# Ternary FFN weights made inside a selective-scan loop: whole pieces of 512 columns in SBUF against halves of 256 columns in PSUM

## What was changed

The piece is handled in two halves of 256 columns, in two PSUM banks (`bank_p` and `bank_q`). Each half gets two matmuls: one of the magnitudes with the ones (the sums), one of the magnitudes with the identity (the words), side by side in one bank. VectorE then has four instructions for each half: scale, one comparison of the magnitude, product with the sign, product with the scale; the words stay in PSUM up to the last one. ScalarE makes the sign in place of the bf16 copy. ScalarE's slots move from 9 and 10 to 13 and 14, TensorE's from 20 to 18 and 20, VectorE's from 20, 24 and 28 to 18 and 20, where they stand directly behind the scans. TensorE's use of `bank_p` at slot 20 waits for the first half. The constants are rounded at the start. In the tail the second Bitnet weight's last comparison moves ahead of the last tile's output in the ternary FFN, and the third weight's magnitude and scale move from the FFN to the attention.

```diff
     N, PER = 512, KD * HID // 512
-    ACT_AT, PE_AT, DVE_HIGH_AT, DVE_LOW_AT, DVE_SCALE_AT, POOL_AT = (9, 10), 20, 20, 24, 28, (6, 8)
+    H = N // 2
+    ACT_AT, PE_AT, DVE_AT, POOL_AT = (13, 14), (18, 20), (18, 20), (6, 8)
...
     def act(self, act, nc, k, m):
         if m == self.ACT_AT[0]:
...
             act.wait_ge(self.w_in[k % 2], 16 * (k // 2 + 1))
             if k:
 
                 act.wait_ge(self.w_ready, k)
             nc.scalar.activation(self.mag, self.w[:, k % 2], ACT.Abs).then_inc(self.mag_ready, 1)
         if m == self.ACT_AT[1]:
-            nc.scalar.activation(self.wb, self.w[:, k % 2], ACT.Copy).then_inc(self.rounded, 1)
+            nc.scalar.activation(self.sign, self.w[:, k % 2], ACT.Sign).then_inc(self.rounded, 1)
 
     def pe(self, pe, nc, k, m):
-        if m == self.PE_AT:
-            pe.wait_ge(self.mag_ready, k + 1)
-            pe.wait_ge(self.rounded, 1)
-            pe.wait_ge(self.zgated, 4 * k + 4)
-            nc.tensor.matmul(self.bank[:], self.ones_bd[:], self.mag, start=True, stop=True).then_inc(self.summed, 1)
+        for i in range(2):
+            if m == self.PE_AT[i]:
+                cut = self.mag[:, i * self.H:(i + 1) * self.H]
+                if i == 0:
+                    pe.wait_ge(self.mag_ready, k + 1)
+                    pe.wait_ge(self.rounded, 2)
+                    if k + 1 < NG:
+                        pe.wait_ge(self.dt_copied, k + 2)
+                    else:
+                        pe.wait_ge(self.duT_copied, 4 * k + 3)
+                else:
+                    pe.wait_ge(self.zgated, 4 * k + 4)
+                nc.tensor.matmul(self.banks[i][:, 0:self.H], self.ones_bd[:], cut, start=True, stop=True)
+                nc.tensor.matmul(self.banks[i][:, self.H:], self.ident_h[:], cut, start=True, stop=True).then_inc(self.summed, 1)
 
     def dve(self, dve, nc, k, m):
-        if m == self.DVE_HIGH_AT:
-            dve.wait_ge(self.summed, k + 1)
-            nc.vector.tensor_scalar(self.tsc, self.bank[:], 1.0 / 64.0, 1e-8, ALU.mult, ALU.max).then_inc(self.scale_ready, 1)
-
-            dve.wait_ge(self.scale_ready, k + 1)
-            dve.wait_ge(self.rounded, k + 2)
-            if k:
-                dve.wait_ge(self.diff_ready, k)
-            nc.vector.scalar_tensor_tensor(self.high, self.tsc, 257.0 / 512.0, self.wb, ALU.mult, ALU.is_lt).then_inc(self.high_ready, 1)
-        if m == self.DVE_LOW_AT:
-            nc.vector.scalar_tensor_tensor(self.low, self.tsc, -257.0 / 512.0, self.wb, ALU.mult, ALU.is_gt).then_inc(self.low_ready, 1)
-        if m == self.DVE_SCALE_AT:
-            dve.wait_ge(self.high_ready, k + 1)
-            dve.wait_ge(self.low_ready, k + 1)
-            nc.vector.tensor_tensor(self.high, self.high, self.low, ALU.subtract).then_inc(self.value_ready, 1)
-            dve.wait_ge(self.value_ready, k + 1)
-            nc.vector.tensor_tensor(self.high, self.high, self.tsc, ALU.mult).then_inc(self.tern_ready, 1)
+        for i in range(2):
+            if m == self.DVE_AT[i]:
+                done, cut = 2 * k + i, slice(i * self.H, (i + 1) * self.H)
+                sums, words = self.banks[i][:, 0:self.H], self.banks[i][:, self.H:]
+                dve.wait_ge(self.summed, done + 1)
+                if done:
+                    dve.wait_ge(self.value_ready, done)
+                nc.vector.tensor_scalar(self.scale[:], sums, 1.0 / 64.0, 1e-8, ALU.mult, ALU.max).then_inc(self.scale_ready, 1)
+
+                dve.wait_ge(self.scale_ready, done + 1)
+                nc.vector.scalar_tensor_tensor(words, self.scale[:], 257.0 / 512.0, words, ALU.mult, ALU.is_lt).then_inc(self.beyond_ready, 1)
+                dve.wait_ge(self.beyond_ready, done + 1)
+                dve.wait_ge(self.rounded, k + 3)
+                nc.vector.tensor_tensor(words, words, self.sign[:, cut], ALU.mult).then_inc(self.signed, 1)
+                dve.wait_ge(self.signed, done + 1)
+                if k:
+                    dve.wait_ge(self.diff_ready, k)
+                nc.vector.tensor_tensor(self.value[:, cut], words, self.scale[:], ALU.mult).then_inc(self.value_ready, 1)
...
@@ Mamba loop, TensorE, slot 20
                         if c == 0:
                             pe.wait_ge(dt_copied, g + 1)
+                            if g:
+                                pe.wait_ge(ternary.value_ready, 2 * g - 1)
...
@@ Mamba loop, VectorE
                         if 0 <= j < NG and m % 2 == 0:
                             scan(s)
                             scan(s + 1)
+                        if 0 <= j < NG:
+                            ternary.dve(dve, nc, j, m)
                         for c in range(CI):
...
                             pre_piece(g, m)
-                        if 0 <= j < NG:
-                            ternary.dve(dve, nc, j, m)
...
@@ TernaryFFN, VectorE
             if output:
                 q, par = output
+                if q == 2:
+                    bit.quant_below(dve, 1)
+                if q == 3:
+                    bit.quant_above(dve, 1)
...
-                if q == 2:
-                    bit.quant_below(dve, 1)
         skewed(dve, NT, 4, work)
-        bit.quant_above(dve, 1)
-        bit.quant_scale(dve, 2, a[0])
...
@@ Attention, TensorE
                 if i == 0:
 
-                    pe.wait_ge(bit.scaled, 3)
+                    pe.wait_ge(bit.scaled, 2)
...
+                if i == 1:
+                    bit.quant_pe(pe, 2, po)
...
@@ Attention, ScalarE and VectorE
+            if rot and rot[0] == 0:
+                bit.quant_act(act, 2)
...
+            if rot and rot[0] == 2:
+                bit.quant_scale(dve, 2, po)
```

More of the change, by code:

```diff
@@ L106, in __init__ @@
         self.w = sb("tern_w", [P, 2, self.N])
-        words = sb("tern_words", [P, 5, self.N], BF16)
-        self.mag, self.wb, self.tsc, self.high, self.low = [words[:, i] for i in range(5)]
+        words = sb("tern_words", [P, 3, self.N], BF16)
+        self.mag, self.sign, self.value = [words[:, i] for i in range(3)]
         self.diff = words[:, 0:2].rearrange("p i n -> p (i n)").bitcast(F32)
[L110 to L115, removed]
+        self.ones_f = self.w[:, 1, 0:P]
+        self.ones_bd, self.ident_h = sb("tern_ones", [P, P], BF16), sb("tern_ident", [P, P], BF16)
+        self.scale = sb("tern_scale", [P, self.H], BF16)
+        (self.ones_in, w0_in, w1_in, self.rounded, self.mag_ready, self.summed, self.scale_ready, self.beyond_ready, self.signed,
+         self.value_ready, self.diff_ready, self.w_ready, w0_stored, w1_stored) = sem(
+            "ones_in w0_in w1_in rounded mag_ready summed scale_ready beyond_ready signed "
+            "value_ready diff_ready w_ready w0_stored w1_stored")
         self.w_in, self.stored = (w0_in, w1_in), (w0_stored, w1_stored)
@@ L122, in load @@
     def load(self, sp, k):
+        if k == 1:
+            sp.wait_ge(self.rounded, 1)
         if k >= 2:
@@ L129, in store, with round_constants @@
         sp.dma_start(self.part(self.dsts, k), self.w[:, k % 2]).then_inc(self.stored[k % 2], 16)
+    def round_constants(self, act, nc, ident):
+        act.wait_ge(self.ones_in, 16)
+        nc.scalar.activation(self.ones_bd[:], self.ones_f, ACT.Copy).then_inc(self.rounded, 1)
+        nc.scalar.activation(self.ident_h[:], ident, ACT.Copy).then_inc(self.rounded, 1)
     def act(self, act, nc, k, m):
         if m == self.ACT_AT[0]:
-            if k == 0:
-                act.wait_ge(self.ones_in, 16)
-                nc.scalar.activation(self.ones_bd[:], self.ones_f, ACT.Copy).then_inc(self.rounded, 1)
             act.wait_ge(self.w_in[k % 2], 16 * (k // 2 + 1))
@@ L170, in pool @@
     def pool(self, pool, nc, k, m):
         if m == self.POOL_AT[0]:
-            pool.wait_ge(self.tern_ready, k + 1)
-            nc.gpsimd.tensor_tensor(self.diff, self.high, self.w[:, k % 2], ALU.subtract).then_inc(self.diff_ready, 1)
+            pool.wait_ge(self.value_ready, 2 * k + 2)
+            nc.gpsimd.tensor_tensor(self.diff, self.value, self.w[:, k % 2], ALU.subtract).then_inc(self.diff_ready, 1)
         if m == self.POOL_AT[1]:
@@ L264, in mamba @@
         ternary = TernaryPieces(lambda names: make("p", names), sb, io, w_dram)
-        ternary.bank, ternary.zgated = bank_q, zgated
+        ternary.banks, ternary.dt_copied, ternary.duT_copied, ternary.zgated = (bank_p, bank_q), dt_copied, duT_copied, zgated
         PE_IN, ACT_IN, DVE_CONV, ACT_TANH, DVE_U = (0, 4, 6, 10), (1, 5, 7, 11), (1, 5, 7, 11), (2, 6, 8, 12), (2, 6, 8, 12)
@@ L320, in _ @@
                 sp.dma_start(ternary.ones_f, io["ones_bd"]).then_inc(ternary.ones_in, 16)
-                for k in range(2):
-                    ternary.load(sp, k)
+                ternary.load(sp, 0)
                 def c_quad(g, nq):
@@ L339, in _ @@
                         ternary.store(sp, j - 1)
-                    if 1 <= j < NG - 1:
+                    if 0 <= j < NG - 1:
                         ternary.load(sp, j + 1)
@@ L437, in turn_back @@
```

(19 more changed lines are left out.)

## What the kernel has to compute

```python
def _ternary_weight(w, group_size):          # 64
    wb = w.astype(jnp.bfloat16)
    wg = wb.reshape(-1, group_size)
    scale = jnp.clip(jnp.mean(jnp.abs(wg), axis=-1, keepdims=True), 1e-08, None)
    q = jnp.clip(jnp.round(wg / scale), -1.0, 1.0)
    qs = (q * scale).reshape(w.shape).astype(w.dtype)
    return w + jax.lax.stop_gradient(qs - w)
```

```python
def _quant_weight(w):
    scale = jnp.mean(jnp.abs(w)) + EPS
    wq = jnp.clip(jnp.round(w / scale), -1.0, 1.0)
    return (wq, scale)
```

## Baseline

| what | value |
|---|---|
| median of three runs | 1202.58 us |
| profiled execution, its own time | 1204.41 us |
| its span (slowest core; the eight span 1189.2 to 1202.6) | 1202.6 us |
| busy share of the span: PE, DVE, POOL, ACT | 84%, 80%, 70%, 56% |
| busy in one loop stretch of 110 us (510 to 620): PE, DVE, POOL, ACT | 103.82, 100.71, 97.48, 75.49 us |
| granted TensorE clock in that stretch | 1.00 of full speed |
| ScalarE idle before the magnitude (L140) until GpSimd's last write of the piece before (L176) | 50.9 us in all, 7 times |
| VectorE idle before the convolution (L927) until ScalarE's `m_hv` (L681) | 11.3 us in all, 15 times |

### Its profile

How to read it: one execution, slowest core, us unless ns; L and a number is a source line. 1 busy time by engine, 2 the same in 40 slices (tenths; PEclk the granted TensorE clock), 3 DMA queues, 4 the chain that set the end, 5 groups by cost and what they waited for, 6 DMA issues and landing times. The chain is left out here.

```text
span 1202.6 us, 17442 instructions; the slowest of 8 cores (1189.2 to 1202.6 us)
## 1 busy us (share of the span) xinstructions
PE 1010.4 (84%) x6754; PEld 747.4 (62%) x6754; DVE 961.8 (80%) x959; ACT 677.3 (56%) x1113; POOL 846.5 (70%) x493
## 2 busy tenths in 40 slices
PE   4589979989998999899989989998999758878124
PEld 1256657767776776677667767776776536746112
DVE  4198899889989998998899799989979424545886
ACT  2775675687649756865785678559654114212223
POOL 0386799789879987998799789879997502311610
PEclk9788999999999999999999999999998958977566
DMA  5400050025012201410140013002200143000000
GB/s 139 141 1 1 19 176 1 1 89 158 1 34 91 89 1 37 141 37 1 37 175 1 16 61 136 19 3 91 85 10 1 44 130 126 36 1 2 0 0 18
DMA packets 39603, 64.61 MB, mean 54 GB/s; under 512 B 21600, under 2 KB 28512, under 8 KB 34784
## 3 DMA queue, kind: packets, MB, share of 16 engines
q1 hardware_dynamic: 39520, 63.49, 16.7%
HBM read 59.54 MB, written 3.93 MB: 53 GB/s over the span
## 5 line engine op out<-in xcount | busy, mean ns | idle before, releaser
L818 POOL TENSOR_TENSOR m_h<-m_h,m_c_b 128x1024 f32<-128x1024 f32 x256 | 604.9, 2387 | 103.9 <-DVE m_h L906 103.9
L906 DVE TENSOR_TENSOR_SCAN m_h<-m_dA,m_bu 128x1024 f32<-128x1024 f32 x256 | 571.8, 2271 | 29.2 <-PE m_bu L399 16.7
L657 ACT ACTIVATE m_dA<-m_delta,m_a_neg 128x504 f32<-128x504 f32 x512 | 334.7, 707 | 46.9 <-DVE m_h L906 46.9
L399 PE MATMUL m_bu<-m_diag,m_duT 64*128 64x256 f32 x2048 | 277.9, 403 | 53.4 <-DVE m_h L906 51.8
L420 PEld LDWEIGHTS m_y<-m_ident,m_h 128*128 128x128 f32 x2048 | 235.1, 144 | 80.0 <-issue 62.8
L420 PE MATMUL m_y<-m_ident,m_h 128*128 128x128 f32 x2048 | 277.5, 280 | 0.0
L399 PEld LDWEIGHTS m_bu<-m_diag,m_duT 64*128 64x128 f32 x2048 | 187.1, 190 | 114.5 <-DVE m_h L906 68.8
L837 POOL TENSOR_TENSOR m_diag<-m_ident,m_bT 128x1024 f32<-128x1024 f32 x32 | 65.4, 2044 | 19.3 <-ACT m_bT L701 19.3
L480 PE MATMUL m_bank_q<-m_w_in,m_xg 128*128 128x128 f32 x512 | 63.3, 277 | 1.8 <-DVE m_sz L955 1.8
L480 PEld LDWEIGHTS m_bank_q<-m_w_in,m_xg 128*128 128x128 f32 x512 | 60.2, 193 | 2.6 <-DVE m_sz L955 2.3
L564 PE MATMUL m_bank_q<-m_w_out,m_sz 128*128 128x256 f32 x256 | 60.4, 380 | 1.6 <-DVE m_xtok L964 0.9
(11 more groups left out here) (296 smaller groups left out, 1370.1 us busy)
## 6 DMA issues: line engine op xcount, KB each, us to landing
m_c_b<-c_scr SPq DMA_DIRECT2D x32, 1024.0 KB, 5.1
m_xg<-in_xT SPq DMA_DIRECT2D x32, 128.0 KB, 2.9
m_xtok<-in_x SPq DMA_DIRECT2D x8, 512.0 KB, 6.1
m_cg<-in_cT SPq DMA_DIRECT2D x8, 512.0 KB, 4.2
w_ternary<-m_tern_w SPq DMA_DIRECT2D x8, 256.0 KB, 3.2
t_w<-w_ternary SPq DMA_DIRECT2D x2, 1024.0 KB, 11.1
m_w_in<-in_w_in SPq DMA_DIRECT2D x2, 512.0 KB, 5.3
m_tern_w<-in_w_fc SPq DMA_DIRECT2D x4, 256.0 KB, 3.8
```

What stands on the lines that cost most here:

```text
L399: last = nc.tensor.matmul(out, duT[rows, k % 3, tau, :], diag[rows, (4 * j + nq) % DIAG_RING, tau], start=True, stop=True)
L657: nc.scalar.activation(dA[:, block_no % DA_RING, :, n, :, 1:], by_tile(delta[:, k % DELTA_RING, :])[:, :, :, 1:], ACT.Exp, scale=a_neg[:, ...
L818: nc.gpsimd.tensor_tensor(h[:, s % H_RING], h[:, s % H_RING], c_b[:, nq].rearrange("p n (h b t) -> p h b n t", h=2, t=P)[:, half], ALU.mul ...
L906: nc.vector.tensor_tensor_scan(h[:, s % H_RING].rearrange("p b n t -> p (b n t)"), dA[:, block_no % DA_RING, half * 2:half * 2 + 2].rearra ...
```

## Timing with the edit

Faster: a run takes 2.7% less time than it did.

The kernel after takes 1171.93 us (median; the lowest run 1171.61), against 1201.93 us before (four runs by then). The ratio is 0.9727, with a 95% interval of 0.9685 to 0.9769: about 30 us less. It is 1197.1 us before (118 cores) and 1166.4 us after (28 cores).

A forecast was written before the change was run, and what follows sets the result against it. In the loop TensorE and VectorE were taken to hold each other in step, both nearly full. The terms 25 - 2 + 2 + 2 = 27 us off gave 1176 us, between 1163 and 1190.

The forecast's parts named there:

- ScalarE's later slots: In the loop: the magnitude's later slot frees ScalarE of 50.9 us of waiting; at most 11.3 us can count, 2 taken.
- the tail: Between FFN and attention: the 2.26 us comparison leaves the chain, against some tenths for the scale put into attention; 2 us.
- VectorE's work: In the loop: five instructions of 7.8 us a group become eight of 3.3 us, 4.5 us less, 36 us in all.
- Why the old instructions were long: In the loop: VectorE's two slow instructions (2.42 and 2.47 us) have both inputs in SBUF and end when GpSimd's instruction ends.
- The loop's share of the end: In the loop: 25 us of TensorE's idle time, less 2 for added matmuls, plus 2 for ScalarE's later slot.
- half of TensorE's 49.6 us of waiting for scans: In the loop: a faster VectorE can give back TensorE's idle time for the scans; half is taken, 25 us.
- the added matmuls: In the loop: TensorE gets three short matmuls more a group, about 0.3 us; 2 us subtracted in all.
- Slot 18 as the danger: In the loop: VectorE waits at slot 18 for late matmuls, losing 3 to 4 us a group; time then about 1200 us.

## Looking back

### Why the prediction was right, and where its steps were off

The time came out as forecast, 1171.93 against 1176 us, faster, within the range. Two terms of the sum were mis-sized (ScalarE's later slots and the tail, 2 us each), and most of the loop's gain was put down to one cause where two are needed. That the sum came so near is in part luck: the short instructions by themselves gave 7.6 us where 23 were put down to them, and the rest came only together with the slots.

The main cause of the 30 us: in the loop VectorE no longer waits for GpSimd inside its instructions, and ScalarE no longer waits at slot 9 for GpSimd's last write of the piece before. With both, and the tail unchanged, the loop gives 22 to 24 us; alone they give 7.6 and 4.5. The tail gives the other 7 us, because TensorE no longer waits for the third Bitnet weight's scale before attention.

**VectorE's work: right.** Forecast: five instructions of 7.8 us a group become eight of 3.3 us, 36 us in all. In the traces VectorE's part of the piece fell from 61.3 to 27.2 us, and its busy time in the whole span from 961.8 to 928.4.

**Why the old instructions were long: right, and now shown.** The forecast said that the two longest ones end when GpSimd's instruction ends. They did not work that long, they waited. The timelines of GpSimd and VectorE in the kernel before, one group (start, length; x2 is two products in a row):

```profile
498.88 4.87 POOL L818 TENSOR_TENSOR m_h<-m_h,m_c_b 128x1024 f32<-128x1024 f32 x2
...
500.31 1.21 DVE L166 TENSOR_TENSOR m_tern_words<-m_tern_words 128x512 bf16<-128x512 bf16 x1
501.56 2.47 DVE L168 TENSOR_TENSOR m_tern_words<-m_tern_words 128x512 bf16<-128x512 bf16 x1
```

GpSimd's second product ends at 503.75 and VectorE's L168 at 504.03; the first product ends at about 501.3 (an estimate: half of the 4.87 us) and L166 at 501.52, though the forecast did not count L166 among them. In the last group L166 took 0.53 us, against a median of 1.20: it began at 934.43, and GpSimd's product ended at about 934.8 (estimated in the same way). The profile books this wait as busy time of the instruction, so no list of waits shows it. The page "SBUF — State Buffer" of the Trainium skill, section "Who interferes with whom", says that a VectorE instruction with two SBUF inputs contends with a GpSimd instruction that reads SBUF, and that one with at most one SBUF input, outside the two-port modes, does not. The traces agree: with only the comparison's and the sign product's results put back into SBUF, the sign product took up to 1.94 us; with one input in PSUM it takes 0.432 us each time. That kernel lost 25.9 us of core mean (mean span of the cores with a granted clock of at least 0.915) against the kernel after, all of the loop's gain. Up to 16.1 us of them came by way of TensorE, which waited for the bank until VectorE's last instruction although the comparison is the last to read it there, so the instructions' own share of the loss is not shown.

**The loop's share of the end: right in size, incomplete in cause.** Forecast: half of TensorE's 49.6 us of waiting for scans, 25 us, less 2 for the added matmuls, and 2 us for ScalarE's later slots. Measured: with the loop's changes alone the core mean fell by 22.2 us; TensorE's wait fell by 17.3, to 32.3 us in the kernel after. The half was a choice, not worked out, and what was measured is about a third. The rest of the loop's gain shows as less busy time of TensorE (823.8 us before and 815.9 after, from the first scan to the last), and its cause stays open; the ends of matmuls are modelled in the profile. The 2 us for the added matmuls were not measured by a run. And the slots are no side term. The core mean (over all executions of a kernel) is, with the tail as after:

| loop | ScalarE at 9, 10 | ScalarE at 13, 14 |
|---|---|---|
| VectorE's five long instructions | 1190.3 | 1185.8 (worked out: 1192.6 - 6.8) |
| four short ones a half, words in PSUM, at slots 18 and 20 | 1182.7 | 1166.4 |
| four a half, words in SBUF | not run | 1192.3 |

The short instructions alone (all of the loop's change but ScalarE's slots) give 7.6 us, ScalarE's slots alone 4.5, both 23.9. The main cause of the loop's gain is the two together: VectorE no longer waits for GpSimd inside its instructions, and ScalarE no longer stands at slot 9, in program order, until GpSimd's write at slot 8 has landed. With only the first, ScalarE stood there for 64.5 us in place of 50.9, and VectorE paid by waiting 24.3 us for `m_hv`. The step of the forecast that failed is that a faster VectorE gives TensorE its idle time back by itself: TensorE's wait for the scans was 49.6 us before, 47.2 with ScalarE's slots alone, 46.6 with the short instructions alone, and 32.3 with both. Why 12 of the 24 us come only with both is argued from these waits, not shown by a run of its own. Nor did a run try VectorE's new slots with the five long instructions.

**Slot 18 as the danger: the wait is there, the loss is not.** Forecast as the way to no gain: VectorE waits at slot 18 for matmuls of a full TensorE, and loses 3 to 4 us a group by it. It does wait, 9.1 us in all, 1.1 a group. But TensorE is the one that is behind there, so VectorE loses little that it could have used: with the comparison and the sign product left out of the kernel after, VectorE was busy 10.8 us less, its wait for TensorE before the scans grew from 33.0 to 39.3 us, and the core mean fell by 2.1 us.

**The tail: mis-sized.** Forecast 2 us, from the 2.26 us comparison on the chain. Measured 6.8 us with the tail's changes alone (ratio 0.9929). The step that failed was to price only the instruction that was moved. TensorE's first instruction of attention waited for the third scale, which VectorE made last of all in the FFN. Tile 0 had been normalised at 1031.74 us and TensorE was idle for 5.70 us before it turned tile 0 at 1051.42; so the transpose, the copy and the projection of tile 0 (from 1051.42 to 1055.90 us) stood behind that wait too. Now only the second scale is waited for, and they run while the FFN's last tile is normalised: in the kernel after TensorE turns tile 0 at 1019.89, and the last tile is normalised from 1023.06 on.

The sum: 27 us forecast, 30 measured, 22 to 24 of them in the loop and 7 in the tail.

### What to carry to other kernels

An instruction whose duration varies from one execution of the loop to the next, or lies far above the same shape elsewhere in the trace, is worth comparing by its end with the instructions of the other engines: VectorE with both inputs in SBUF beside a busy GpSimd is such a case, and moving one input to PSUM took the sign product from a median of 1.91 us to 0.43. It makes the duration steady rather than short: with GpSimd idle the product with the scale took 0.29 us from SBUF and 0.42 us with one input in PSUM. When a wait on a semaphore leaves the chain, price all that stood behind it in program order, not the instruction that raised it. And two stalls that feed one another (here VectorE's and ScalarE's, both on GpSimd) can be worth much more together than each alone, so undo a change's parts from both ends, from before and from after.

### What the runs showed of the hardware

VectorE's instructions with both inputs in SBUF waited for GpSimd's. It goes the other way round too, and here the price of the wait had nothing to do with the size of the waiting instruction. In the tail of the kernel after GpSimd adds one column, beside a VectorE instruction with both inputs in SBUF; timeline:

```profile
1016.81 2.32 DVE L1956 SCALAR_TENSOR_TENSOR b_tern<-b_hq_hqT,b_thr,b_tern 128x2048 bf16<-128x2048 f32 x1
1016.98 2.21 POOL L1058 TENSOR_TENSOR t_vareps<-t_meanvar,k_eps_ln 128x1 f32<-128x1 f32 x1 [1.28 <-DVE t_meanvar L1052]
```

The addition of 128x1 took 2.21 us and ended 0.06 us after VectorE's; for the FFN's last tile, without such a neighbour, the same line took 0.20 us on the chain. The lengths of GpSimd's instructions are rough in this profile, but its next instruction started only at 1019.26 us, just behind VectorE's end at 1019.13.
